# Attention: order of two probability blocks' transpositions, their products and the score chunks on one core

**Trace summary.** One profiled execution on the slowest core, in us unless ns is written; L12 is line 12 of the kernel. 1 busy time (PEld: TensorE's weight loads), 2 busy tenths in 40 slices (PEclk: granted clock), 3 DMA queues, 4 the chain that ended last, 5 costly groups with the idle time before them and its releaser, 6 DMA issues. The chain is left out here.

```text
span 2123.6 us, 36700 instructions
## 1 busy us (share of the span) xinstructions
PE 1955.3 (92%) x10850; PEld 1596.2 (75%) x10850; DVE 1521.5 (72%) x2540; ACT 1094.3 (52%) x2350; POOL 785.8 (37%) x569
## 2 busy tenths in 40 slices
PE   4999999879999999999999999999988889879998
PEld 3678778657877777788777887888777778766776
DVE  6777876357778777777777777777766667756665
ACT  2345453246666566666666666666643434431111
POOL 1057801062110521005201033111057888868652
PEclk9999999989999999999999999999989999998999
DMA  5233332231211111211112111112147677768985
GB/s 211 84 124 119 104 109 80 80 109 41 80 59 38 52 51 57 69 46 51 52 46 80 41 56 50 47 33 88 41 160 235 222 244 231 240 187 259 286 249 170
DMA packets 152421, 243.11 MB, mean 114 GB/s; under 512 B 31186, under 2 KB 72274, under 8 KB 147796
## 3 DMA queue, kind: packets, MB, share of 16 engines
q1 hardware_dynamic: 102688, 157.15, 23.5%
q10 hardware_dynamic: 34740, 46.38, 6.9%
q0 software_dynamic: 14848, 37.81, 6.0%
HBM read 173.96 MB, written 67.31 MB: 114 GB/s over the span
## 5 line engine op out<-in xcount | busy, mean ns | idle before, releaser
L838 ACT ACTIVATE pt_hi<-p_tr 128x512 fp32r<-128x512 f32 (+3 forms) x640 | 342.3, 535 | 314.4 <-PE p_tr L979 310.7
L908 DVE TENSOR_TENSOR pt_lo<-p_tr,pt_hi 128x512 fp32r<-128x512 f32 (+3 forms) x640 | 390.5, 610 | 154.8 <-ACT pt_hi L838 149.3
L824 ACT ACTIVATE prob<-p_s,neg_max 128x512 f32<-128x512 f32 (+3 forms) x640 | 397.7, 622 | 66.0 <-DVE neg_max L901 27.7
L896 DVE TENSOR_REDUCE chunk_max<-p_s 128x1 f32<-128x512 f32 (+2 forms) x576 | 358.1, 622 | 67.0 <-PE p_s L959 58.5
L979 PE MATMUL p_tr<-cst,prob 128*128 128x128 f32 x2176 | 344.7, 274 | 7.1 <-issue 6.8
L753 POOL TENSOR_TENSOR q_hi<-pair_raw,cst 128x512 fp32r<-128x512 f32 x64 | 82.4, 1288 | 676.6 <-PE p_s L959 600.9
L979 PEld LDWEIGHTS p_tr<-cst,prob 128*128 128x128 f32 x2176 | 268.5, 141 | 67.2 <-issue 7.5
L73 PE MATMUL p_o<-pt_hi,v_hi 128*128 128x512 f32 (+3 forms) x640 | 284.3, 444 | 30.6 <-DVE head_out L926 26.5
L954 PE MATMUL p_s<-k_hi,q_hi 128*128 128x512 f32 (+3 forms) x640 | 238.4, 372 | 17.6 <-POOL k_lo L756 13.9
L958 PE MATMUL p_s<-k_lo,q_hi 128*128 128x512 f32 (+3 forms) x640 | 252.5, 395 | 0.0
L959 PE MATMUL p_s<-k_hi,q_lo 128*128 128x512 f32 (+3 forms) x640 | 235.2, 367 | 0.0
(11 more groups left out here) (204 smaller groups left out, 4159.0 us busy)
## 6 DMA issues: line engine op xcount, KB each, us to landing
pair_raw<-in_wgu SPq DMA_DIRECT2D x32, 1024.0 KB, 7.4
qk_heads<-t SPq DMA_DIRECT2D x80, 256.0 KB, 2.6
pair_raw<-qk_heads SPq DMA_DIRECT2D x80, 256.0 KB, 3.3
inv_cols<-inverse_sums ACTq DMA_DIRECT2D x64, 256.0 KB, 3.3
o_heads<-head_out ACTq DMA_DIRECT2D x64, 256.0 KB, 2.5
dn_raw<-in_wdn SPq DMA_DIRECT2D x32, 512.0 KB, 3.7
pair_raw<-o_heads SPq DMA_DIRECT2D x16, 1024.0 KB, 11.4
expert_rows<-rows_out ACTq DMA_DIRECT2D x32, 384.0 KB, 6.3
```

Source lines behind the costliest of these rows:

```text
L824: nc.scalar.activation(prob[:, m % HU, 0:w], p_s[:, m % SRING, 0:w], ACT.Exp, bias=neg_max[:, row % NRING:row % NRING + 1], accum_out=chun ...
L838: nc.scalar.activation(pt_hi[:, m % PRING, x:TG], p_t[:, m % TRING, x:TG], ACT.Copy)\
L896: v.tensor_reduce(chunk_max[:, row % NRING, c:c + 1], s, AX.X, ALU.max).then_inc(max_chain, 1)
L908: v.tensor_tensor(pt_lo[:, m % PRING, x:TG], p_t[:, m % TRING, x:TG], pt_hi[:, m % PRING, x:TG].bitcast(F32), ALU.subtract).then_inc(pt_re ...
```

**Timings so far.**

- time, median of 3 runs (lowest to highest): 2127.99 us (2126.35 to 2152.75)
- span of the profiled execution: 2123.6 us
- TensorE (PE) busy: 1955.3 us, 92%
- PE weight loads (PEld) busy: 1596.2 us, 75%
- VectorE (DVE) busy: 1521.5 us, 72%
- ScalarE (ACT) busy: 1094.3 us, 52%
- mean granted TensorE clock, share of full speed: 0.972
- 800 to 1200 us, inside the attention: PE / DVE / ACT busy: 383.49 / 309.47 / 267.80 us of 400
- chunk maxima, L896 on DVE: count, mean: 576, 622 ns
- low parts, L908 on DVE: count, first and last start: 640, 450.6 and 1548.3 us
- group outputs, L926 on DVE: count, median: 64, 1074 ns

**Reference program.**

```python
H, HKV, HD = (16, 4, 128)
q = rope(x @ Wq + bq); k = rope(x @ Wk + bk); v = x @ Wv + bv
scores = jnp.einsum('bgjtd,bjsd->bgjts', q, k) * scale
scores = jnp.where(tril_mask, scores, -jnp.inf)
wei = jax.nn.softmax(scores, axis=-1)
out = jnp.einsum('bgjts,bjsd->bgjtd', wei, v)
return out @ Wo + bo
```

**Modification.** In every group the units go in pairs. For an even unit both its transpositions and those of the next one come first; then the product that each unit releases and the chunk behind it follow, one unit after the other. ScalarE and VectorE follow the same list: two copies before two exponentials, two subtractions before two maxima. The output of the preceding group comes after the pair's second product, where it came before the second unit.

```diff
@@ turns
             for u, (g, r, k) in enumerate(...):
-
+                if k % 2 == 0:
+                    yield "unit", g, r, k
+                    yield "unit", g, r, k + 1
+                yield "product", g, r, k
                 if k == LAG - 1 and (g, r) != groups[0]:
                     yield "out", *groups[NG * g + r - 1], 0
-                yield "unit", g, r, k
                 want = ...
@@ scalar and vector: head
-                do = {"chunk": chunk, "unit": unit, ...}
+                do = {"chunk": chunk, "unit": unit, "product": lambda *_: None, ...}
@@ tensor: head
                     last.then_inc(bank_filled, 1)
                     waiting.append((g, r, k))
+
+                def product(g, r, k):
                     if len(waiting) > LAG:
                         multiply(*waiting.pop(0))
 
-                do = {"chunk": chunk, "unit": unit, "out": lambda *_: None}
+                do = {"chunk": chunk, "unit": unit, "product": product, "out": lambda *_: None}
```

More of the change, by code:

```diff
@@ L866, in store @@
                                         head_out[:, n % 2:n % 2 + 1, :]).then_inc(out_stored[n % 2], 16)
-                do = {"chunk": chunk, "unit": unit, "out": lambda *_: None}
+                do = {"chunk": chunk, "unit": unit, "product": lambda *_: None, "out": lambda *_: None}
                 for what, *at in opening if begin else turns(more):
@@ L927, in out @@
                                     inv_cols[:, n % 2, :].rearrange("p (q i) -> p i q", i=4), ALU.mult).then_inc(out_ready, 1)
-                do = {"chunk": chunk, "unit": unit, "out": out}
+                do = {"chunk": chunk, "unit": unit, "product": lambda *_: None, "out": out}
                 for what, *at in opening if begin else turns(more):
```

**Outcome.** Change in run time: +0.48%.

With the change the kernel takes 2141.35 us (median of 20 runs, 2132.65 to 2156.7); the kernel before takes 2130.82 us (median of 20, 2124.82 to 2152.75). The ratio is 1.0048, with a 95% interval of 1.0029 to 1.0067: no change at 2%, but about 10 us slower where 9 us faster was forecast. The execution that was profiled took 2153.9 us, with a span of 2152.1: one of the longest of the twenty, while the profiled one of the kernel before (2127.99) was a little under its median.

A forecast was written before the change was run, and what follows sets the result against it. TensorE was taken to set the attention's pace, busy 383 of 400 us. 256 pairs save 22 us, boundaries lose 13: 9 us less, 2119 us, range 2094 to 2150, no change at 2%.

The forecast's parts named there:

- The step that failed: Attention on TensorE: first passes behind transpositions cost 480 ns against 393; pairing leaves 320 of 640 entries, saving 28 us.
- The boundary between groups: VectorE does both subtractions and a maximum before the group's output: loss 0.1 to 0.3 us at 64 boundaries, some 13 us.
- The rival of the forecast: ScalarE's two 0.60 us copies delay the exponential; TensorE waits 0.2 us in 320 pairs: about 2183 us; chance of slower 0.10.
- within a group they should: Within a group of the attention, the other engines should keep up with TensorE, so the pairs' saving holds.
- the PSUM buffers are reused at the same distance: Ground for the engines keeping up within a group: PSUM buffer reuse unchanged, products still lagging two units.

**Why the prediction was wrong.**

**What happened.** The kernel went from 2130.82 to 2141.35 us because the saving that was to pay for the new order is not there: transpositions and first passes, TensorE's waits apart, take 382.4 us in place of 383.3. What the order costs is then left over. In the profiled executions the attention grew by 17.7 us: 7.1 at the three later head starts (a wait and a lower clock together), some 4 at the boundaries between groups, and the remaining 6 or so within the groups. The forecast was 9 us less, 2119, with 2094 to 2150 us as the range.

**The step that failed: "the first pass of a product costs more behind transpositions than behind another long matmul, because its weight load has only short matmuls to hide behind", so that "the 320 pairs save about 0.087 us each, 28 us".** The observation was right: the first pass, behind transpositions, takes 480 ns and the pass after it 393, and with half as many such places the distances from first to second pass did fall, by 24.3 us. The reading was wrong. Those 87 ns are not a price of changing over from transpositions to a product; they are the end of the last transposition. From the first of n transpositions to the second pass of a 512-column product the kernel before takes 0.45, 0.56 and 0.67 us for n of 2, 3 and 4, and the changed one 1.00 and 1.11 for 7 and 8: 0.11 for each and 0.23 over, which is the distance of any such pass. Two blocks apart cost 0.67 twice, 1.34 us; together they cost 1.11, and the second product, now behind a score chunk, 0.23: again 1.34. The forecast had put 0.35 us down for a block of four transpositions, which take 0.44, and booked the missing 0.09 as a separate cost that could be saved.

Seven kernels show it. Over the attention, transpositions and first passes together, less TensorE's waits in them, take 383.3 us before and 382.4 after the change, and 382.2 to 384.6 in five variants that put the old order back on one or two engines or drop the row sums. Issuing each transposition twice in the kernel before raised a full block's 0.67 us to 1.11, the same as two blocks in a row.

The Trainium skill, in "TensorE: Matmul & The Clock Gate", section "LDWEIGHTS (loading the stationary operand)", gives columns divided by 1.2 as the nanoseconds of a weight load; for the 128 columns here that is an estimate of 107 ns. The spacing of 0.109 us (the median) agrees with it: each transposition has a weight load of its own, and they follow one another at that pace. The trace's own record of such a load is longer, 141 ns in the mean, so the agreement is with the spacing alone. No run took the weight loads away, so that they set the pace is an inference.

**The boundary between groups** was forecast to lose 0.1 to 0.3 us at each of 64, 13 in all, since VectorE puts two subtractions and a maximum ahead of the group's output. The mechanism held. At 55 of the 60 boundaries within heads VectorE goes from the second subtraction through the maximum to the output without a pause, and at all 60 the next group's first product starts 0.05 to 0.13 us after the output's end. The size was too large. From a group's first transposition to its first product the median went from 3.77 to 4.36 us, of which 0.44 is the block that is now transposed within it; 0.15 is left. Added up, the 60 stretches grew by only some 4 us beyond their added transpositions (232.8 to 259.3 us, 22.2 for the transpositions), because behind groups of four units several got shorter (4.63 to 4.37 us at one). With 0.44 us for the added block in place of 0.35, the forecast's own numbers (4.7 us after, 4.23 + 0.44 before) would have left next to nothing: the same misreading made the saving and this loss too large.

**The rival of the forecast** was that two copies in a row on ScalarE hold up the exponential that frees the second score chunk's buffer: 0.2 us in each of 320 pairs, 64 us. The wait is there and about half that size: the distances into score chunks grew by 32.7 us and those inside them by 6.9, and with ScalarE alone back in its old order the former fell from 159.9 to 133.2 us. But some 23 of the 32.7 us lie at the group boundaries, ahead of a product that waits for the group output anyway; there the wait for the output fell from 26.5 to 6.2 us. Leaving out the row sums showed the same from the other side: the exponentials came earlier, the wait for the output rose to 9.0 us, and the boundaries stayed at 259.8 us. Within the groups the distances into chunks grew by only 3 us, so "within a group they should" keep up was nearly right. At the three later head starts they grew by 7 us and stay so with ScalarE put back; the cause there is open.

**Undoing the order on the other engines does not help.** With TensorE alone in the new order the kernel takes 2161.52 us, with only ScalarE put back 2163.42, with only VectorE put back 2167.73. The first two trade the wait for the exponential for a larger one: transpositions wait for the subtraction that frees one of the two buffers (64.0 us), or the product for the group output (57.0 us). The third keeps it (20.8 us) and adds one for that subtraction (35.7 us). The forecast's sentence that "the PSUM buffers are reused at the same distance" is true of TensorE's list, but not of when the subtraction runs.

**The sum.** With the saving set to nothing, the forecast's own loss of 13 us gives about 2141 us, what was measured. The match is luck: the boundaries lost some 4 us and not 13, and the losses at the head starts and within the groups were not in the forecast. By kind, the profiled attention's 17.7 us are 39.6 more into and inside score chunks, 18.8 less waiting in transpositions and products, and 3.1 less in everything else. One profiled execution of each kernel shows this, the changed one among its longest, so the 17.7 us need not be typical; without the row sums the two stretches differ by 9.3 us.

**What to carry to other kernels.**

An instruction that looks slow behind another may hold the tail of the one before it: before a cost of changing over is booked as a saving, add up the distance from start to start over runs of different length and see whether anything is left over at length zero. Where several engines follow one list of turns, regrouping the work of one moves the waits to the next buffer in the ring, and the edges (narrow blocks, group boundaries, loop starts) show it first. A new wait is not yet a loss: where the engine goes on to wait for something else, add up the whole stretch up to the end of the last wait. Busy time tells none of this: TensorE's busy time in the attention rose with the span, from 1047.87 to 1066.80 us, for the same work.

**What the runs showed of the hardware.**

At the start of a head TensorE had idled for 2.46 us, then waited 1.80 us for the exponential, and ran at its lower level: the passes of a 512-column chunk follow each other at 0.43 us in place of 0.23. PE of the changed kernel at the third head's start:

```profile
1016.03 1.56 PE L981 MATMUL p_tr<-cst,prob 128*128 128x128 f32 x7 [2.46 <-issue]
1017.25 0.78 PE L956 MATMUL p_s<-k_hi,q_hi 128*128 128x512 f32 x1
1017.82 0.63 PE L960 MATMUL p_s<-k_lo,q_hi 128*128 128x512 f32 x1
1018.25 0.63 PE L961 MATMUL p_s<-k_hi,q_lo 128*128 128x512 f32 x1
1020.68 0.79 PE L956 MATMUL p_s<-k_hi,q_hi 128*128 128x512 f32 x1 [1.80 <-ACT prob L826]
1021.27 0.63 PE L960 MATMUL p_s<-k_lo,q_hi 128*128 128x512 f32 x1
```

Busy us and instructions of each engine, the granted clock as a share of 2.4 GHz, DMA share and GB/s around that start, before and after the change:

```profile
1013.00:1040.00 27.00, 25.49 (x137) 20.07 (x137) 21.54 (x42) 18.66 (x51) 5.09 (x4) 0.95 0.17 44
```

```profile
1013.00:1040.00 27.00, 22.26 (x107) 17.88 (x106) 16.25 (x33) 12.71 (x35) 5.10 (x4) 0.81 0.19 52
```

The clock is granted at 2.4 or 1.2 GHz, so 0.81 means that 10 of the 27 us were at the lower level, against some 3 before. The intervals that hold the three later head starts grew by 7.1 us in all, with the wait and the lower clock both in it; the two were not separated.
